# Unread TensorE products in the layernorm gaps and ahead of the recurrence of an eight-core tower kernel

## What was changed

A new helper issues products of the first 128 columns of the identity tile, read as bf16, with all 256 columns of it, into PSUM bank 7 (bank 2 ahead of the recurrence). Nothing reads the result. In each of the nine layernorms 2 of them come before the wait for the sum, 2 before the wait for the squares and 14 behind the second product; 12 stand ahead of TensorE's first wait in the recurrence.

```diff
+WARM_RES, WARM_SQUARE, WARM_RSTD, WARM_START = 2, 2, 14, 12
...
+    def keep_warm(self, pe, n, bank=7):
+
+        one = self.ident[:, :].bitcast(BF16)
+        for _ in range(n):
+            pe.matmul(self.ps[:, bank, 0:2 * D], one[:, 0:D], one, start=True, stop=True)
...
     def tensor(pe):
+        core.keep_warm(pe, WARM_RES)
         pe.wait_ge(core.s_res, ready)
         pe.matmul(centred, core.centre_w[:, :], src[:, :], start=True, stop=True).then_inc(s_centred, 1)
+        core.keep_warm(pe, WARM_SQUARE)
         pe.wait_ge(s_sq, at + 1)
         pe.matmul(var, core.mean_w[:, :], sq[:, :], start=True, stop=True).then_inc(s_var, 1)
+        core.keep_warm(pe, WARM_RSTD)
...
             @block.tensor
             def _(pe):
+                core.keep_warm(pe, WARM_START, 2)
                 pe.wait_ge(s_zero, 1)
```

## What the kernel has to compute

```python
h = tok(x)            # patch embedding; a layernorm inside
h = layernorm(h + attention0(h))
h = layernorm(h + moe8_relu(h))
h = layernorm(h + bidirectional_mamba(h))
h = layernorm(h + lstm_experts(h))      # 4 experts: encoder, attention, LSTM both ways over 49 positions, gates, decoder
h = layernorm(h + linear_attention(h))
h = layernorm(h + moe64(h))
h = layernorm(h + lru(h))               # a causal sum over positions with complex powers as taps
h = layernorm(h + moe8_gelu(h))

def _layernorm(x, axis=-1, eps=1e-05):
    m = jnp.mean(x, axis=axis, keepdims=True)
    v = jnp.var(x, axis=axis, keepdims=True)
    return (x - m) / jnp.sqrt(v + eps)

def step(carry, xt):                    # of the LSTM
    h, c = carry
    zg = xt @ Wi + h @ Wh + b
    i, f, g, o = jnp.split(zg, 4, axis=-1)
    c = jax.nn.sigmoid(f) * c + jax.nn.sigmoid(i) * jnp.tanh(g)
    h = jax.nn.sigmoid(o) * jnp.tanh(c)
    return ((h, c), h)
```

## Baseline

| what | value |
|---|---|
| median of 3 runs (lowest to highest) | 819.83 us (816.56 to 865.11) |
| the profiled execution, its own time | 815.83 us |
| its span on the slowest core | 812.9 us |
| spans of the eight cores | 802.3 to 812.9 us |
| mean granted TensorE clock of the cores | 0.910 to 0.922 |
| TensorE busy (matmul) | 620.2 us (76%) |
| VectorE busy | 480.9 us (59%) |
| ScalarE busy | 291.5 us (36%) |
| GpSimd busy | 94.5 us (12%) |
| products of the recurrence (L1589) | 189.7 us in 6,144 |
| instructions | 20,538 |

### Profiler output for the unedited kernel

The page is one execution under the profiler, slowest core; times in us unless marked ns, Lnnn a source line. Parts: engine busy times, 40 slices in busy tenths (PEclk is TensorE's granted clock), DMA queues, the critical chain, the costliest instruction groups (busy, mean ns, idle before and its releaser), DMA issues. The chain is left out here.

```text
span 812.9 us, 20538 instructions; the slowest of 8 cores (802.3 to 812.9 us)
## 1 busy us (share of the span) xinstructions
PE 620.2 (76%) x8737; PEld 535.3 (66%) x8737; DVE 480.9 (59%) x1333; ACT 291.5 (36%) x810; POOL 94.5 (12%) x169
## 2 busy tenths in 40 slices
PE   4888445666688977777777777777896879798777
PEld 2677334555577867566666666666795469798766
DVE  1267699964765561567777777777413436365643
ACT  1223754512555857122222222222344333122243
POOL 0000034511133130000000000000000100820200
PEclk9969569859799999889999999999999789899899
DMA  8993000000104311910000000000692020685100
GB/s 253 333 348 128 1 0 1 1 0 1 72 1 175 105 37 70 321 70 4 3 4 3 4 4 3 4 3 4 199 335 114 0 97 15 187 291 165 34 1 5
DMA packets 13765, 69.02 MB, mean 85 GB/s; under 512 B 1520, under 2 KB 4970, under 8 KB 10474
## 3 DMA queue, kind: packets, MB, share of 16 engines
q1 hardware_dynamic: 13674, 67.72, 25.4%
HBM read 67.56 MB, written 0.15 MB: 83 GB/s over the span
## 5 line engine op out<-in xcount | busy, mean ns | idle before, releaser
L1589 PE MATMUL banks<-region,el_ht 128*32 128x256 f16 x6144 | 189.7, 277 | 60.5 <-DVE el_ht L1642 56.1
L1589 PEld LDWEIGHTS banks<-region,el_ht 128*32 128x32 f16 x6144 | 157.9, 98 | 92.4 <-DVE el_ht L1642 79.3
L1599 ACT ACTIVATE el_z<-el_z 128x96 f32<-128x96 f32 x96 | 27.2, 283 | 148.0 <-DVE el_z L1625 148.0
L2189 PE MATMUL banks<-h,region 128*128 128x196 f32 x320 | 60.2, 339 | 2.3 <-DMA region<-in_m_w 2.0
L2189 PEld LDWEIGHTS banks<-h,region 128*128 128x128 f32 x320 | 56.0, 197 | 3.3 <-DVE region L2250 2.2
L829 PE MATMUL banks<-region,ident 128*128 128x196 f32 x128 | 33.0, 417 | 24.7 <-POOL region L928 21.0
L1616 DVE STREAM_TRANSPOSE el_turned<-banks 128x256 f32<-128x256 f32 x96 | 43.3, 451 | 11.2 <-PE banks L1589 8.1
L1238 PE MATMUL banks<-region 128*128 128x196 f32 x256 | 46.3, 332 | 0.4 <-ACT region L1351 0.4
L829 PEld LDWEIGHTS banks<-region,ident 128*128 128x128 f32 x128 | 27.7, 241 | 28.2 <-POOL region L928 24.3
L1238 PEld LDWEIGHTS banks<-region 128*128 128x128 f32 x256 | 42.4, 190 | 1.8 <-issue 1.0
L1630 DVE SCALAR_TENSOR_TENSOR el_pair<-el_z 128x64 f32<-128x64 f32 x98 | 22.1, 226 | 34.7 <-ACT el_z L1599 33.6
(11 more groups left out here) (411 smaller groups left out, 1131.9 us busy)
## 6 DMA issues: line engine op xcount, KB each, us to landing
region<-in_m_w SPq DMA_DIRECT2D x16, 960.0 KB, 12.7
region<-in_moe_w SPq DMA_DIRECT2D x4, 2048.0 KB, 24.4
region<-in_el_wi SPq DMA_DIRECT2D x8, 1024.0 KB, 5.0
region<-in_el_wh SPq DMA_DIRECT2D x4, 2048.0 KB, 31.3
region<-in_eb_w SPq DMA_DIRECT2D x4, 1920.0 KB, 18.6
region<-m_comb SPq DMA_DIRECT2D x16, 392.0 KB
region<-in_ef_w SPq DMA_DIRECT2D x4, 1024.0 KB, 9.0
region<-m_comb SPq DMA_DIRECT2D x16, 98.0 KB
```

Of the source, the lines that this page charges most:

```text
L1589: mm = pe.matmul(ps[32 * j:32 * j + 32, d, 0:WIDE], ht[d][:, k, 32 * e:32 * e + 32], parts[:, d, k, e, j, w, :, :], start=(n == 0 and w == ...
L1599: act.activation(z[d][:, INNER], take(INNER), ACT.Tanh, scale=0.5).then_inc(s_gate[d], 1)
L2189: mm = pe.matmul(ps[:, bank(p) + j, i * TOK:(i + 1) * TOK], w[:, j, u * D:(u + 1) * D], h[:, :], start=True, stop=True)
```

## A guess before measuring

At stage boundaries the prediction took one chain as the bound: layernorm, then the next stage's first products, mostly at the lower clock. Savings of 9 us, less 1 to 2 us for fillers, put it about 8 below 818: 810 us, range 802 to 820.

## On the chip

Faster: a run takes 0.75% less time than it did.

| what | before | after |
|---|---|---|
| median of 5 runs (lowest) | 817.55 us (816.56) | 811.9 us (811.1) |
| ratio of the runs, 95% interval | | 0.9925 [0.9897, 0.9953] |
| span of the profiled execution, slowest core | 812.9 us | 810.1 us |
| spans of the eight cores | 802.3 to 812.9 us | 796.8 to 810.1 us |
| mean granted TensorE clock of the cores | 0.910 to 0.922 | 0.932 to 0.947 |

The kernel became 0.75% faster, about 6 us. In a later set of runs the same change gave 0.9895 [0.9825, 0.9966].

The account below looks back on a forecast made before the run.

Parts of the forecast that it names:

- That the low clock behind the gaps can be given back: Behind the layernorms and at the recurrence's start, unread products give back the low clock; 9 us saved over all boundaries.
- What the fillers cost: 14 unread products take 1.8 to 2.3 us at full clock, about 3.6 at half, delaying the next stage up to 1 us.
- The stage behind the LSTM experts: At the start of linear attention, half of 5.04 us of products, less the fillers' delay, is saved: about 1 us.
- The recurrence: At its start, where the granted clock is 0.76, a quarter of 7 us is saved: about 1.7 us.
- Mamba: At the start of the Mamba stage, eight products at the lower clock give back about 1.5 us.
- LRU: In the LRU stage VectorE is as busy as TensorE, 4.63 against 4.56 us, so at most 0.7 us is saved.
- The other boundaries at 1 us each: The other four stage boundaries save 1 us each, less where the weights are still loading.
- The last mixture: At the boundary ahead of the last mixture of experts, 1 us saved, less if weights are still loading.
- The sum: Over all boundaries 9 us saved, less 1 to 2 us for fillers outlasting their gap: about 8 us below 818 us.

## Afterwards

### Why the prediction was right, and where its steps missed

**The main cause.** The kernel became faster because TensorE's clock is no longer at its low level (0.50 of full speed) for much of the time behind the layernorms: over the 8 us behind seven of them it was 0.50 to 0.79, and 0.84 to 1.00 with 14 unread products behind each. With these 14 products behind each layernorm's second product as the only addition the kernel took 0.9912 [0.9842, 0.9983] of the time before, and on cores with an undisturbed clock the median span was 801.8 us against 807.7; the whole change gave 0.9925 [0.9897, 0.9953] and, in a later set of runs, 0.9895 [0.9825, 0.9966]; the 12 products ahead of the recurrence alone gave 1.0007 [0.9961, 1.0053]. The prediction said 810 us and about 8 us saved, by this mechanism; 811.9 us were measured, and about 6 us. The mechanism was right; the size came out near with the help of luck, as the terms below show.

**That the low clock behind the gaps can be given back: right.** Eight products at the start of the Mamba stage took 1.56 us instead of 2.95, and the same eight at the start of linear attention the same. The Trainium skill, "TensorE: Matmul & The Clock Gate", section "What's actually happening", puts it as "the default state is throttled, and activity releases the throttle". This trace agrees: at the start of linear attention the fillers themselves ran slowly (2.90 us for 14, 1.69 elsewhere), and the first real product behind them ran at full clock.

**What the fillers cost: sized too high.** The prediction had 14 of them at 1.8 to 2.3 us at full clock and about 3.6 us at the low one, and up to 1 us of delay. They took 1.69 us at full clock and 2.2 to 3.2 us where it was low for some or all of them. At the start of linear attention on the slowest core (2.90 us) the next stage's first product came 4.02 instead of 3.58 us after the layernorm's second product, 0.4 us late; on five of the eight cores it was not late at all.

**The stage behind the LSTM experts: too low.** The prediction had about 1 us for linear attention: half of 5.04 us of products, less the delay of the fillers. The stage got shorter by 4.1 us (28.06 to 23.95 us), by 2.4 us in a second execution, and by 3.3 us when fillers stood in that one layernorm only. Since it took 26.87 us in another execution without fillers there, 1.2 to 4.1 us is what the runs bound. The step that failed is the length of the low stretch: the prediction looked at 5.7 us, and the clock was low longer. On the slowest core the first eight products gave back 1.39 us and the eight behind them 1.09, less 0.4 of delay, and the stage took 25.84 instead of 27.86 us. On five of the eight cores 32 products later in the stage also took 2.62 us instead of about 4.2, and there the stage took 23.9 us.

**The recurrence: expected gain not found.** The prediction had 1.7 us for its first steps. The clock of its first 6 us did rise, from 0.74 to 0.99 (mean of the cores), but fell to 0.70 in the next 6 us, where it had been 1.00; the whole recurrence took 245.5 us against 244.65, and 244.95 in a second execution. With the 12 fillers ahead of it as the only addition the recurrence took 243.65 us, 0.7 to 1.0 us less than in three executions without them, and the kernel 1.0007 [0.9961, 1.0053] of its time. Part of the low stretch moved to a later step. Why the whole recurrence got no shorter although its first 42 us had less low clock (7.2 us instead of 10.0, counting twice the missing share of the granted clock) is open.

**Mamba: right for TensorE, wrong for the stage.** The eight products got shorter by 1.39 us, as predicted, the stage by 0.5. VectorE's timeline on core 6 before and then after shows what holds it:

```profile
82.98 2.29 DVE L936 CAST ss_sel<-ss_pick 128x4096 bf16<-128x4096 f32 x1
85.32 4.58 DVE L947 SCALAR_TENSOR_TENSOR region<-region,small 128x192 f32<-128x192 f32 x12
```

```profile
82.50 2.29 DVE L947 CAST ss_sel<-ss_pick 128x4096 bf16<-128x4096 f32 x1
84.70 4.24 DVE L958 SCALAR_TENSOR_TENSOR region<-region,small 128x192 f32<-128x192 f32 x12
```

VectorE does a cast of 2.29 us beside the products and starts the convolution behind it, 4.62 us after the Newton step's operation before the change (80.70 us) and 4.49 us after it (80.21 us). The prediction took a faster group of products for a faster stage without asking what VectorE did meanwhile.

**LRU: at most 0.7 us forecast, none shown.** Its products took 4.78 us instead of 7.39 on the slowest core, and TensorE waits for VectorE at the end instead. The stage took 11.42 us instead of 11.71, but also 11.41 in two executions without fillers ahead of it. The bound from VectorE's busy time held.

```profile
764.44 7.39 PE L2431 MATMUL banks<-h,region 128*128 128x196 f32 x32 [2.56 <-PEq L2144]
772.36 0.60 PE L257 MATMUL banks<-res,centre_w 128*128 128x196 f32 x2 [0.53 <-DVE res L2468]
```

```profile
760.92 4.78 PE L2443 MATMUL banks<-h,region 128*128 128x196 f32 x32 [1.03 <-PEq L2156]
768.16 0.60 PE L266 MATMUL banks<-res,centre_w 128*128 128x196 f32 x2 [2.24 <-DVE res L2480]
```

**The other boundaries at 1 us each: wrong one by one, and the give-back was where the weights arrive.** The prediction counted four; beside those above there are five: attention0, the first mixture, the LSTM experts (147.25 us ahead of the recurrence instead of 147.48), the mixture of 64 experts (1.8 us less, within its scatter) and the last mixture. Attention0 gained 2.8 us and the first mixture of experts lost 2.8. The clock rose in both, but VectorE then came to a piece of the recurrent weights 2.3 to 3.9 us before it had landed, and TensorE's wait for VectorE let the clock fall inside the stage. Two changes to the kernel show it. Without fillers in the first two layernorms attention0 took 22.81 us, the first mixture 35.94, the wait was at most 0.5 us, and the kernel took 0.9937 [0.9884, 0.9989], as with them. (With only the 14 products behind every layernorm two cores waited 0 and 0.8 us for the weights, and took 35.69 and 35.91 us.) With the recurrent weights loaded ahead of weights needed later the wait was gone, and the first mixture took 35.5 to 35.8 us on three of four undisturbed cores, and the median span of undisturbed cores was 799.4 us against 802.9. On the fourth it took 39.49 us, because the fillers hadn't brought the clock back; the same was seen with the whole change on one core of eight in one execution and on two in another. So the wait explains the loss on most cores, and a clock that stays low on the rest. The Trainium skill, same page, section "HAM oscillation — how this bites in real kernels", describes a loop in which a wait for a transfer drops the clock for the products behind it. The trace agrees in this, with VectorE in between: VectorE waited 3.30 us for the transfer, TensorE 2.63 us for VectorE, and then products that take 1.59 and 1.49 us took 2.98 and 2.78.

**The last mixture: 1 us of gain expected, a change in neither direction shown.** It took 35.94 us instead of 34.61. But it took 35.96 and 37.65 us in two executions without fillers ahead of it, and 35.98, 34.45 and 36.38 in three with them, so the 1.3 us are within what executions differ by. The rows of core 6 show why fast first products gave nothing there. Before the change its first eight products ran at the low clock, and after it they don't:

```profile
777.12 2.96 PE L653 MATMUL banks<-h,region 128*128 128x196 f32 x8
...
784.23 1.59 PE L659 MATMUL banks<-region 128*128 128x196 f32 x8 [1.07 <-DVE region L722]
785.66 1.49 PE L653 MATMUL banks<-h,region 128*128 128x196 f32 x8
```

```profile
772.67 1.57 PE L664 MATMUL banks<-h,region 128*128 128x196 f32 x8
775.46 0.33 PE L573 MATMUL banks<-ident,moe_cw 98*8 98x98 f32 x2 [1.21 <-DVE moe_cw L607]
...
779.74 1.71 PE L670 MATMUL banks<-region 128*128 128x196 f32 x8 [1.07 <-DVE region L733]
781.24 2.82 PE L664 MATMUL banks<-h,region 128*128 128x196 f32 x8
```

But those eight stood beside the router's chain on VectorE. From the start of the eight to the first down product it is 7.11 us before and 7.07 after: TensorE waits 1.21 us for the router instead. Then, in this execution, the clock fell behind these waits, and the low stretch landed on eight products that nothing hides, 2.82 us instead of 1.49. That the waits are what lets it fall is argued from the order of the rows; no run took them away.

**The sum** came out near because the misses cancel, which is luck: up to 3 us more in linear attention, nothing from the recurrence, less from Mamba, and attention0's 2.8 us given back in the first mixture.

### What to carry to other kernels

Where TensorE idles for a few us at every stage boundary and the rows behind it show products at half speed, unread products behind its last work of the stage are a cheap way to have the clock back, as long as they fit the gap: here 14 short ones in 1.7 to 3.2 us. Count the gain only where TensorE's products end last; beside a VectorE chain (LRU, Mamba, the router) products that took 1.4 to 2.6 us less moved the stage by 0.5 us or less. Compare a stage with more than one execution before calling it changed: stages without any fillers differed by 1 to 3 us between executions here. Then look at what the faster stage runs into next: a load that was just in time before makes a new wait, and that wait lets the clock fall again at a worse place.

### What the runs showed of the hardware that was not expected

- Early in the trace the granted clock of a stretch can't be trusted alone. In the kernel before it reads 1.00 between 21 and 29 us on core 6, yet eight products of 196 columns (L440) took 2.94 us there and took 1.55 us with the fillers. The length of a known product is the safer sign.
- The clock fell next to idle times of 2.56 us (ahead of the LRU's products before the change, which took 7.39 us and 4.78 with fillers) and 2.63 us (in the first mixture after it), and in the last mixture next to two of 1.21 and 1.07 us with about 3 us of products between them. I had not expected it behind gaps as short as the last two.
- The fillers don't bring the clock back each time: at the end of attention0 the same 14 products were followed by full clock on most cores, and by the low one on one or two of eight in each execution of the whole change. With the weights reordered eight products took 2.98 us on such a core and 1.59 on another.
